# Cross and masked attention: first scores behind the values, context padded to 128 rows, one 512-column product ahead of each half's scores

## The edit

In the cross and masked stages the first half of the scores is issued right behind the first half of the values, ahead of the routing's turn, the turn of h and the first transposed scores. Ahead of each half of the scores TensorE multiplies the identity by `causal_q` (128 rows, 512 columns) into the PSUM tile that the scores then overwrite. The transpose of the normalised heads (`v_heads_back`) moves from the end of VectorE's step to the next step, behind `high`. The context tile and its weights are padded from 96 to 128 rows with zeros in all four context users; the DMA still writes 96 rows.

```diff
-        weight("a0", "a0_wkv", [C, 2 * D])
+        weight("a0", "a0_wkv", [128, 2 * D])
...
-        ctxT = sb("ctxT", [C, RING, T])
+        ctxT = sb("ctxT", [128, RING, T])
...
-                        e.dma_start(ctxT[:, s, :], ctx_dram[:, 0, s, :]).then_inc(s_ctx[s], 16)
+                        e.dma_start(ctxT[0:C, s, :], ctx_dram[:, 0, s, :]).then_inc(s_ctx[s], 16)
...
             def pe_scores(e, it, half):
+                if due(2 * it.n + half):
+                    e.wait_ge(s_mx, at(s_mx, 2 * it.n + half))
+                if not causal:
+                    e.matmul(S_ps[:, 0, :], ident_r[:, :], causal_q[:, :], start=True, stop=True)
                 if half == 0:
                     e.wait_ge(s_qT, at(s_qT, it.n + 1))
                     e.wait_ge(s_kx, at(s_kx, it.n + 1))
-                if due(2 * it.n + half):
-                    e.wait_ge(s_mx, at(s_mx, 2 * it.n + half))
...
                         if it := item(L + 3):
                             pe_values(e, it, 0)
+                        if it := item(L):
+                            pe_scores(e, it, 0)
                         if post:
                             pe_post_turn(e, item)
                         if it := item(F):
                             pe_hT(e, it)
                         if it := item(L + 2):
                             pe_scoresT(e, it, 0)
-                        if it := item(L):
-                            pe_scores(e, it, 0)
                         if it := item(L + 3):
                             pe_values(e, it, 1)
...
                         if it := item(F + 1):
                             high(e, it)
+                        if it := item(O):
+                            v_heads_back(e, it)
                         if it := item(1):
                             norm(e, it, h[:, it.s, :])
...
                         if it := item(L):
                             v_max(e, it, 1)
-                        if it := item(L + 3):
-                            v_heads_back(e, it)
...
+            e.memset(ctxT[C:128], 0.0).then_inc(consts_ready, 1)
...
+    for name in ("a0_wkv", "a1_wk", "a1_wv", "a2_wkv", "a3_wk", "a3_wv"):
+        a[name] = np.pad(a[name], ((0, 128 - C), (0, 0)))
```

More of the change, by code:

```diff
@@ L115, in build @@
         weight("a1", "a1_wq", [D, D])
-        weight("a1", "a1_wk", [C, D])
-        weight("a1", "a1_wv", [C, D])
+        weight("a1", "a1_wk", [128, D])
+        weight("a1", "a1_wv", [128, D])
         weight("a1", "a1_bq", [D, 1])
@@ L121, in build @@
         weight("a3", "a3_wq", [D, 512])
-        weight("a3", "a3_wk", [C, 512])
-        weight("a3", "a3_wv", [C, 512])
+        weight("a3", "a3_wk", [128, 512])
+        weight("a3", "a3_wv", [128, 512])
         weight("a3", "a3_wo", [128, 4, D])
@@ L126, in build @@
         weight("a2", "a2_wq", [D, D])
-        weight("a2", "a2_wkv", [C, 2 * D])
+        weight("a2", "a2_wkv", [128, 2 * D])
         weight("b2", "b2_wqkv", [D, 192])
@@ L247, in build @@
         consts_ready = sem("consts_ready")
-        N_CONSTS = 13
+        N_CONSTS = 14
         eps_ready = sem("eps_ready")
@@ L360, in sync @@
                             e.wait_ge(s_qkv, at(s_qkv, (g - 1) * RING + s + 1))
-                            e.dma_start(ctxT[:, s, :], ctx_dram[:, g, s, :]).then_inc(s_ctx[s], 16)
+                            e.dma_start(ctxT[0:C, s, :], ctx_dram[:, g, s, :]).then_inc(s_ctx[s], 16)
                         for i in range(3 * (g - 1), min(3 * g, 2 * NREG - 1)):
@@ L2658, in _ @@
             e.memset(ones[:], 1.0).then_inc(consts_ready, 1)
-            e.wait_ge(consts_ready, 3)
+            e.memset(ctxT[C:128], 0.0).then_inc(consts_ready, 1)
+            e.wait_ge(consts_ready, 4)
             for j in range(4):
```

## The computation

```python
x = x + _L0_xattn_ref(_layernorm(x), ctx_768, ...)                 # cross
x = x + _L0_ffn_ref(_layernorm(x), ...)
x = x + _L1_xattn_ref(_layernorm(x), ctx_768, ...)
x = x + _L1_ffn_ref(_layernorm(x), ...)
x = x + _L2_xattn_ref(_layernorm(x), ctx_768, mask_BxS_bk0, ...)   # masked
x = x + _L2_ffn_ref(x, ...)                                        # self attention and experts
x = x + _L3_xattn_ref(_layernorm(x), ctx_768, ...)
x = x + _L3_ffn_ref(_layernorm(x), ...)
```

## Baseline

| | us |
|---|---|
| median of 3 runs | 1929.82 |
| lowest, highest | 1918.54, 1933.78 |
| the profiled execution's own time | 1932.14 |
| its span | 1930.3 |
| TensorE busy (share of the span) | 1573.1 (81%) |
| VectorE busy | 1325.4 (69%) |
| ScalarE busy | 958.3 (50%) |
| GpSimd busy | 858.7 (44%) |
| mean granted TensorE clock | 0.879 |

### Its profile

The page is one execution under the profiler, slowest core; times in us unless marked ns, Lnnn a source line. Parts: engine busy times, 40 slices in busy tenths (PEclk is TensorE's granted clock), DMA queues, the critical chain, the costliest instruction groups (busy, mean ns, idle before and its releaser), DMA issues. The chain is left out here.

```text
span 1930.3 us, 37548 instructions
## 1 busy us (share of the span) xinstructions
PE 1573.1 (81%) x11614; PEld 1204.3 (62%) x11614; DVE 1325.4 (69%) x4215; ACT 958.3 (50%) x1953; POOL 858.7 (44%) x1432
## 2 busy tenths in 40 slices
PE   5889985977798989798897788888849699999840
PEld 3556664965677778565554455555539598888730
DVE  4886773348787777567764688888647488888522
ACT  2775562533333334357764577777725344444310
POOL 2444544356300000123322778788654555566426
PEclk9995786978899999669976699999969899999965
DMA  6674203821000000000000000000028100000043
GB/s 195 225 245 168 102 11 133 252 69 41 17 1 2 0 1 1 5 7 8 9 5 1 1 1 1 2 8 8 8 83 263 41 15 13 19 20 19 10 147 87
DMA packets 60786, 108.35 MB, mean 56 GB/s; under 512 B 11715, under 2 KB 49620, under 8 KB 59796
## 3 DMA queue, kind: packets, MB, share of 16 engines
q1 hardware_dynamic: 54452, 93.45, 15.3%
q0 software_dynamic: 6144, 12.60, 2.1%
HBM read 89.49 MB, written 52.17 MB: 73 GB/s over the span
## 5 line engine op out<-in xcount | busy, mean ns | idle before, releaser
L716 DVE TENSOR_REDUCE parts<-PS 128x8 fp32r<-128x1024 f32 x192 | 234.5, 1221 | 135.2 <-PE PS L463 134.8
L954 ACT ACTIVATE P<-PS 128x1024 f32<-128x1024 f32 x192 | 198.3, 1033 | 114.1 <-PE PS L478 114.1
L931 ACT CAST qS<-PS 32x512 fp32r<-32x512 f32 x384 | 220.7, 575 | 17.7 <-PE PS L430 14.3
L279 POOL TENSOR_TENSOR ve<-mv,eps_t 128x1 f32<-128x1 f32 x160 | 31.7, 198 | 349.7 <-DVE mv L275 349.4
L1788 DVE SCALAR_TENSOR_TENSOR X<-PS,wt,X 128x128 f32 (+1 forms) x480 | 134.4, 344 | 49.6 <-PE PS L1631 40.9
L478 PE MATMUL PS<-qS,kS 128*128 128x512 f32 x384 | 163.5, 484 | 0.8 <-ACT P L954 0.7
L1920 ACT ACTIVATE P<-PS,w_f_b 128x512 f32<-128x512 f32 x128 | 88.0, 687 | 142.7 <-PE PS L1612 141.2
L430 PE MATMUL PS<-ident_r,parts 128*128 128x128 f32 x768 | 134.1, 317 | 26.5 <-issue 12.9
L1631 PEld LDWEIGHTS PS<-w_f_w,P 128*128 128x128 f32 x1024 | 130.3, 193 | 39.8 <-issue 27.8
L1631 PE MATMUL PS<-w_f_w,P 128*128 128x128 f32 x1024 | 142.2, 283 | 13.7 <-DVE X L1788 11.8
L430 PEld LDWEIGHTS PS<-ident_r,parts 128*128 128x128 f32 x768 | 116.8, 226 | 47.9 <-POOL parts L826 26.1
(11 more groups left out here) (302 smaller groups left out, 4371.6 us busy)
## 6 DMA issues: line engine op xcount, KB each, us to landing
P<-in_f_blob SPq DMA_DIRECT2D x12, 578.0 KB, 4.1
Y<-in_f_blob SPq DMA_DIRECT2D x11, 578.0 KB, 4.4
ctxT<-in_ctxT SPq DMA_DIRECT2D x128, 48.0 KB, 1.7
tok<-hs SPq DMA_DIRECT2D x46, 128.0 KB, 3.4
hs<-yo SPq DMA_DIRECT2D x46, 128.0 KB, 4.1
P<-in_f_blob SPq DMA_DIRECT2D x12, 450.0 KB, 4.6
Y<-in_f_blob SPq DMA_DIRECT2D x11, 450.0 KB, 4.6
w_f_w<-in_f_w SPq DMA_DIRECT2D x2, 1024.0 KB, 5.7
```

Of the source, the lines that this page charges most:

```text
L716: e.tensor_reduce(parts[:, it.s, 0, 8 * half:8 * half + 8, 3, 0], S_ps[:, :, :].rearrange("p i (j t) -> p (i j) t", t=T), AXX, ALU.max)\
L931: m = e.copy(qS[r, it.s % 2, :, j, :], TP[0][r, :].rearrange("p (g t) -> p g t", g=4))
L954: e.activation(P[:, it.s % 2, 8 * half:8 * half + 8, :].rearrange("p h t -> p (h t)"), ST_ps[:, :, :].rearrange("p j n -> p (j n)"), ACT.E ...
```

## Timing with the edit

New time over old: 0.9698, so faster.

The changed kernel takes 1869.71 us (median of 4 runs, 1866.79 to 1870.98), the kernel before 1928.89 us (1918.54 to 1933.78): a ratio of 0.9698 with a 95% interval of 0.9657 to 0.9739, some 59 us less. The profiled execution took 1870.98 us, its span is 1869.2 us; stages and items are read from one profiled execution of each kernel.

A forecast was written before the change was run, and what follows sets the result against it. Late first scores (VectorE idle 1.40 us of a 6.98 us masked item) and, at half clock, TensorE bound the two stages. 1929.8 less 16 (order) less 32 (clock) gives 1882 us, 1848 to 1924 eight times in ten.

The forecast's parts named there:

- the cause given for two thirds of the gain: Cross and masked stages: the added products hold TensorE's clock at its full level, taken as 32 us.
- the prediction's own sum: Whole kernel: 1929.8 us, less 16 for the order, less 32 for the clock, gives 1882 us.
- if the added products hold the clock as in the self stage: Cross and masked stages: on this condition all but the masked stage's entry returns of 49 us; 32 us taken.
- The order's term: Cross and masked items: scores right behind the values save 0.25 us of 6.98 per item, 16 us over 64 items.
- The mechanism: Masked item: first maximum can begin about 0.9 us sooner; the second still waits for the projection, behind ScalarE's qS and hT.
- The clock's term: Cross and masked stages: 18 items at half clock cost 2.72 us more each, 49 us; 32 us taken as returned.
- as foreseen: Entry to the masked stage: its clock fall would not come back, since it comes before the stage's first added product.
- The products: Cross and masked stages: 128 added products of 0.44 us are 57 us of TensorE.
- most of this would fit where TensorE waits: Cross and masked stages: at full clock most of the products' 57 us fits into TensorE's waiting time.
- The padding adds no columns: Context products: padding to 128 rows adds no columns; no time was put on it.
- The case for a slower kernel: 18 slow items: clock still falls, two products of up to 0.79 us add 28 us, ending at 1942 us; chance 0.08.

## Review

### Why the prediction was right, and where it was not

The time, 1869.71 us, lies in the range of 1848 to 1924 us and the direction was right, but the cause given for two thirds of the gain was wrong. That the number fits is in part luck: without the added products the prediction's own sum gives some 1914 us (1929.8 - 16), and the change without them took 1864.82.

**The main cause.** The new order did it all. With the scores and the heads' transpose moved and nothing else, the kernel took 1867.16 us, a ratio to the kernel before of 0.972 (0.966 to 0.978), against 0.9698 (0.9657 to 0.9739) for the whole change. The order acts twice: the item at full clock is shorter (masked 6.98 to 6.65 us, cross 7.28 to 6.69), and TensorE's clock no longer falls to half once the two stages are under way, where the falls had cost some 46 us. Whether the clock holds because the item is shorter or because the work stands in another order is not settled. With the new order and the item lengthened again by additions on VectorE that nothing reads, the falls came back in the cross stage, but in the masked stage, at the old item of 6.98 us, only one short one did.

**The step that failed** was "if the added products hold the clock as in the self stage". They can: alone, in the old order, they held it and shortened the stages. But there they also lengthen the masked item by 0.21 us (6.98 to 7.19), and the kernel took 1914.89 us against 1925.67, a ratio of 0.9955 (0.9921 to 0.999): a good part of what the clock returns is taken back. In the new order there is no fall left for them to prevent: the change without them took 1864.82 us, ratio 0.9704 (0.9645 to 0.9762). The prediction compared with the self stage, saw one likeness (the product) and left out that the other term of its own sum, the new order, might hold the clock by itself. The two terms were added as if they were independent; they were not.

**The order's term was too small.** It was put at 0.25 us per item, 16 us. At full clock the changed kernel returned 0.33 us per masked and about 0.52 us per cross item, 26 us. The mechanism was as told: in the masked stage the first maximum waited 1.40 us for late scores and now waits 0.58, and part of the gain was lost again at the next wait, 0.29 us for the projection, which comes through ScalarE's copies and was not waited for before. The transpose of the heads was not priced. With the scores moved alone the kernel took 1882.14 us, with the transpose moved as well 1867.16, 15 us less; by the profiles some 7 us of the difference lie at the entries of the two stages, where the low clock lasted an item longer, and the rest in the items (masked 6.81 to 6.65 us). It had stood ahead of kx; qT waits for kx, and ScalarE copies qT ahead of qS, which the whole chain waits for.

**The clock's term** was put at 49 us and cut to 32 for falls that might stay. The falls cost some 46 us, none stayed once the stages were under way, and about 40 us came back. The entry to the masked stage stayed at half clock for a while, as foreseen.

**Given back.** The two stages became 66.0 us shorter, the span 61.1: some 5 us went into other parts of the kernel. Outside the two stages all eight profiles, before and after among them, lie within 1438 to 1447 us, so no part of this was traced to a cause.

**The products and the padding** do little for the end. The products were put at 0.44 us each, 57 us; here each took 0.495 (median), 63 us. That most of this would fit where TensorE waits held in the masked stage, whose item takes 6.65 us with them and without; with them the cross stage took 216.0 us, without them 210.3, a cost that the kernel's time resolves poorly: with 128 rows the ratios with and without products are the same. The padding adds no columns, as said. The case for a slower kernel needed falls inside the stages, and there were none.

### What to carry to other kernels

Where TensorE's clock falls in a stage that TensorE does not fill, look first for the wait that lengthens the item: a reordering that shortens it can bring back the clock as well, and so return more than the wait itself (here 26 us of waits and about 40 us of clock). Predict the two together, since one edit can cause both. Work added only to keep TensorE busy competes with that and is worth testing only after it, each part on its own. An instruction on an engine with spare time can still be on the path through what stands behind it in the order of two engines, as the heads' transpose was through kx, qT and qS.

### What the runs showed of the hardware

The granted clock fell to its lower level (1.2 GHz) in the cross and the masked stage of the kernel before, where TensorE was busy some 13.9 of 16 us, and stayed there for 34 to 44 us (the longer fall at the entry to the masked stage apart) although TensorE was then busy 16.00 of 16 us by the profile; in the two windows of a fall shown above it passed fewer instructions (96 and 89) than ahead of the falls (124 and 131). With the order alone it held 1.00 in the masked stage at the same busy time, 13.80 and 13.98 of 16 us. The Trainium skill, page "TensorE: Matmul & The Clock Gate", section "What's actually happening", says that the throttled state is the default and that activity releases it. The cross stage agrees in direction: there the falls came back when the item of the new order was lengthened by additions on VectorE that nothing reads.

With 128 context rows in place of 96, the added ones zero, the clock in the second attention read 1.00 in three windows where it had read 0.77 to 0.83, with the same TensorE instructions in the same order. And the longer item did not bring back the same falls: once the stages were under way, all but one lasted 3 to 4 us, with 0.89 in a window of 16 us, and that one 24 us; in the old order they lasted 34 to 44 us, and whole windows read 0.50. No run here tells why.
